# Last tokens' transposes inside the first gate and up products, last sums in token halves, delayed last step of the output norms

**Profile.** One profiled execution on the slowest core, in us unless ns is written; L12 is line 12 of the kernel. 1 busy time (PEld: TensorE's weight loads), 2 busy tenths in 40 slices (PEclk: granted clock), 3 DMA queues, 4 the chain that ended last, 5 costly groups with the idle time before them and its releaser, 6 DMA issues.

```text
span 629.5 us, 9280 instructions; the slowest of 8 cores (625.6 to 629.5 us)
## 1 busy us (share of the span) xinstructions
PE 594.1 (94%) x2776; PEld 271.6 (43%) x2832; DVE 426.7 (68%) x681; ACT 197.0 (31%) x368; POOL 382.0 (61%) x345
## 2 busy tenths in 40 slices
PE   3699999999979899999999999999999999999994
PEld 1244444455534344444444444444444444444442
DVE  1275933555867877777778777777777857886765
ACT  0244424466672222322322232232230013310243
POOL 9201999300004546999999999999813596624940
PEclk9999999999998999999999999999999999999998
DMA  8999261655410011134224224133431928865433
GB/s 99 163 170 268 94 223 36 201 201 189 147 51 0 2 67 68 35 125 139 75 105 160 77 84 157 50 113 133 165 130 51 317 101 300 300 218 207 179 134 135
DMA packets 28194, 86.08 MB, mean 137 GB/s; under 512 B 2416, under 2 KB 9584, under 8 KB 24816
## 3 DMA queue, kind: packets, MB, share of 16 engines
q1 hardware_dynamic: 19696, 54.54, 24.8%
q0 software_dynamic: 8448, 30.94, 19.0%
HBM read 60.82 MB, written 23.59 MB: 134 GB/s over the span
## 4 chain that ended last, share of the span: by engine, by line
PE 81%; DVE 5%; ACT 5%; issue 5%; DMA 3%; POOL 1%; DVEq 0%; ACTq 0%; POOLq 0%
PE P L550 44%; PE P L814 22%; PE P L299 8%; PE P L331 4%; DVE z L464 3%; DMA proj<-projT 3%; ACT junk L434 2%; PE P L263 1%; ACT lnst L435 1%; PE P L364 1%; PE P L446 1%; DVE xsum L189 1%; ACT lnst L437 0%; ACT junk L732 0%; POOL xf L80 0%
## 5 line engine op out<-in xcount | busy, mean ns | idle before, releaser
L550 PE MATMUL P<-x1t,ring 128*128 128x512 bf16 x751 | 181.3, 381 | 4.0 <-DVE ebuf L569 2.1
L550 PE MATMUL P<-xsum,ring 128*128 128x512 bf16 x565 | 140.5, 383 | 4.0 <-ACT x1t L505 3.4
L189 POOL TENSOR_TENSOR ring<-ring 128x512 bf16<-128x512 bf16 x120 | 135.1, 1158 | 13.1 <-DMA ring<-wgu 9.3
L550 PEld LDWEIGHTS P<-x1t,ring 128*128 128x128 bf16 x768 | 75.1, 98 | 94.8 <-issue 6.5
L611 POOL TENSOR_TENSOR hact<-wbuf,hact 128x512 bf16<-128x512 f32 x24 | 27.8, 1160 | 115.7 <-DVE wbuf L608 114.4
L189 POOL TENSOR_TENSOR stage<-stage 128x512 bf16<-128x512 bf16 x60 | 70.8, 1215 | 44.0 <-DMA stage<-wd 42.1
L550 PEld LDWEIGHTS P<-xsum,ring 128*128 128x128 bf16 x576 | 56.5, 98 | 72.6 <-issue 6.0
L814 PE MATMUL P<-tbuf,hact 128*128 128x512 bf16 x376 | 83.3, 379 | 0.4
L299 PE MATMUL P<-xf,proj 128*128 128x512 bf16 x252 | 58.3, 387 | 16.6 <-DMA proj<-projT 14.9
L814 PE MATMUL P<-tbuf,sbuf 128*128 128x512 bf16 x283 | 62.5, 379 | 0.3
L565 ACT ACTIVATE ebuf<-P 128x512 f32<-128x512 f32 x48 | 28.2, 588 | 100.0 <-PE P L550 100.0
(11 more groups left out here) (84 smaller groups left out, 690.2 us busy)
## 6 DMA issues: line engine op xcount, KB each, us to landing
tbuf<-t_hbm SPq DMA_DIRECT2D x14, 1536.0 KB, 8.3
ring<-wgu POOLq DMA_DIRECT2D x12, 1024.0 KB, 5.1
xtok_sb<-xtok SPq DMA_DIRECT2D x16, 512.0 KB, 3.6
t_hbm<-stage SPq DMA_DIRECT2D x8, 896.0 KB, 5.1
stage<-wd POOLq DMA_DIRECT2D x12, 512.0 KB, 3.6
xf<-xfm POOLq DMA_DIRECT2D x16, 256.0 KB, 25.4
x_hbm<-x1k SPq DMA_DIRECT2D x16, 256.0 KB, 2.0
xres<-x_hbm SPq DMA_DIRECT2D x16, 256.0 KB, 6.9
```

The lines of the kernel that those rows point to most:

```text
L189: out[o] = (p.mark(eng, lambda e, c=c: e.tensor_tensor(d[:, c:c + step], a[:, c:c + step], b[:, c:c + step], op), *toks, *behind),)
L550: fn = lambda e, dk=dk, lhsT=lhsT, rhs=rhs: e.matmul(bank(b), lhsT, rhs, start=(start and dk == 0), stop=(stop and dk == 3), skip_group_ch ...
```

**Old kernel.**

| what | us |
|---|---|
| time, median of 3 | 631.32 (630.61 to 654.95) |
| the profiled execution's own time | 631.02 |
| its span on the slowest core | 629.5 |
| spans of all cores | 625.6 to 629.5 |
| TensorE busy | 594.1 (94%) |
| VectorE busy | 426.7 (68%) |
| GpSimd busy | 382.0 (61%) |
| ScalarE busy | 197.0 (31%) |
| TensorE's share of the chain that ended last | 81% |

**Computes.**

```python
def _rfs(xw, ab, AB, gs):
    dot_products = einsum('...d,rd->...r', xw, ab[:, None] * gs)
    correction = (0.5 * sum(xw * xw, axis=-1))[..., None] * (ab * ab)
    return 1.0 / sqrt(1024) * AB * exp(dot_products - correction)

weights = _rfs(input_weights, xis, exp(xis), proj_matrix)   # (1024, 1024)
feats = _rfs(x, xis, exp(xis), proj_matrix)                 # x: (2, 8192, 1024)
x1 = layernorm(x + einsum('bsr,or->bso', feats, weights))
gate = einsum('bsd,hd->bsh', x1, w_gate / 127)              # (3072, 1024)
up = einsum('bsd,hd->bsh', x1, w_up / 127)
h = silu(gate) * up
out = layernorm(x1 + einsum('bsh,dh->bsd', h, w_down / 127))
```

**Patch.** Token group 14's transposes, and their copy, are listed inside unit 0's gate part, ahead of its last three products; group 15's inside the up part. The sums of the second half of the tokens are made for each half of the token columns apart (`x_half`), all on VectorE, at four places; before, three were on VectorE and two on GpSimd in pieces of 512 columns. In the down products the last step of each output norm (scale and store) is listed behind the following group's sums and statistics, and the very last group is scaled and stored in two halves, the second store from ScalarE's queue.

```diff
-        n = a.shape[-1]
-        step = 512 if eng == "gpsimd" else n
-        for c in range(0, n, step):
-            out[o] = (p.mark(eng, lambda e, c=c: e.tensor_tensor(
-                d[:, c:c + step], a[:, c:c + step], b[:, c:c + step], op), *toks, *behind),)
+        out[o] = (p.mark(eng, lambda e: e.tensor_tensor(d, a, b, op), *toks, *behind),)
...
+    def x_half(pr, h, which):
+
+        toks = tuple(t_x1t[8 * pr + 4 * t + 2 * h + m] for t in range(2) for m in range(2)) + (t_mm1,)
+        out = x_halves.setdefault((pr, h), {0: toks, 1: toks})
+        view = lambda i: x_block(pr, i).rearrange("p (dk n) -> p dk n", dk=4)[:, :, h * 256:(h + 1) * 256]
+        for o in which:
+            one_sum(out, o, view, toks, "vector")
+        if h == 1:
+            both = x_op.setdefault(pr, {0: out[0] + x_halves[pr, 0][0], 1: out[1] + x_halves[pr, 0][1]})
+            for o in which:
+                both[o] = out[o] + x_halves[pr, 0][o]
...
     for u, (n, pr) in enumerate(units):
-        gate_up(u, n, pr, 0, *(last_norm if u == 0 else ()))
         if u == 0:
-            turn(NM - 2, 6)
+            root, apply = last_norm
+            gate_up(u, n, pr, 0, root, lambda: (apply(), turn(NM - 2, 6)))
+            x_half(1, 0, (5, 3, 6))
+        else:
+            gate_up(u, n, pr, 0)
         if u == 1:
-            x_sum(1, 3)
-            x_sum(1, 4)
-        gate_up(u, n, pr, 1)
+            x_half(1, 1, (3, 4))
         if u == 0:
-            turn(NM - 1, 3)
-            x_sum(1, 5)
-            x_sum(1, 6, "gpsimd")
-            x_sum(1, 2, "gpsimd")
+            gate_up(u, n, pr, 1, None, lambda: turn(NM - 1, 3))
+            x_half(1, 0, (4, 2))
+            x_half(1, 1, (5,))
+        else:
+            gate_up(u, n, pr, 1)
+        if u == 1:
+            x_half(1, 1, (6, 2))
...
-        t_o = p.mark("vector", lambda e: e.tensor_scalar(z, z, col(6), col(9), OP.add, OP.mult), t_r, *read)
         i = 8 * pr + 4 * row + m
-        st_out[pr, row, m] = p.dma("sync", f"st{row}{m}", out_h[i * 128:(i + 1) * 128, :].rearrange("p (c n) -> p c n", c=2), z, t_o)
+
+        def apply():
+            t_o = p.mark("vector", lambda e: e.tensor_scalar(z, z, col(6), col(9), OP.add, OP.mult), t_r, *read)
+            st_out[pr, row, m] = p.dma("sync", f"st{row}{m}", out_h[i * 128:(i + 1) * 128, :].rearrange(
+                "p (c n) -> p c n", c=2), z, t_o)
+
+        def apply_halves():
+            toks = []
+            for c in range(2):
+                t_o = p.mark("vector", lambda e, c=c: e.tensor_scalar(
+                    z[:, c, :], z[:, c, :], col(6), col(9), OP.add, OP.mult), t_r, *read)
+                toks.append(p.dma("sync" if c == 0 else "scalar", f"st{row}{m}_{c}",
+                                  out_h[i * 128:(i + 1) * 128, c * 512:(c + 1) * 512], z[:, c, :], t_o))
+            st_out[pr, row, m], st_out["end"] = toks
+
+        to_apply.append(apply_halves if (pr, row, m) == (1, 1, 3) else apply)
...
+    def flush(n):
+        while len(to_apply) > n:
+            to_apply.pop(0)()
...
         elif k == 7:
...
             norm_out(pr, 0, m, q[11], q["q12"], 1, 0, q[22])
+            flush(1 if m < 3 else 0)
...
             norm_out(pr, 1, m, q[22], q["q21"], 0, 1)
+            flush(1 if m < 3 else 0)
```

More of the change, by code:

```diff
@@ L522, in x_sum @@
         one_sum(out, o, lambda i: x_block(pr, i), toks, eng)
+    def x_half(pr, h, which):
[8 more added lines that the diff above has]
+                both[o] = out[o] + x_halves[pr, 0][o]
+    x_halves = {}
     last_norm = []
@@ L750, in norm_out @@
         z = zrow(pr, row, m)
-        t_o = p.mark("vector", lambda e: e.tensor_scalar(z, z, col(6), col(9), OP.add, OP.mult), t_r, *read)
         i = 8 * pr + 4 * row + m
-        st_out[pr, row, m] = p.dma("sync", f"st{row}{m}", out_h[i * 128:(i + 1) * 128, :].rearrange("p (c n) -> p c n", c=2), z, t_o)
+        def apply():
[11 more added lines that the diff above has]
+        to_apply.append(apply_halves if (pr, row, m) == (1, 1, 3) else apply)
+    to_apply = []
+    def flush(n):
+        while len(to_apply) > n:
+            to_apply.pop(0)()
     def add(out, b, sc, other, acc, *tokens):
```

**Predicted.** The prediction took TensorE as the limit, through its waits and the slow clock after them. 4.7 us in the products plus 1.5 us at the end made 6.2 us off 631.3, so 625.1 us, range 622.0 to 628.8.

**Outcome.** The kernel needs nearly the same time, 0.31% less.

| what | before | after |
|---|---|---|
| time, median, us (8 runs each) | 632.17 | 629.71 |
| ratio of after to before, 95% interval | | 0.9969 (0.996 to 0.9979) |
| the profiled execution's own time, us | 631.02 | 628.51 |
| its span on the slowest core, us | 629.5 | 626.6 |
| first gate and up matmul to last matmul, median of the 8 cores, us | 444.77 | 443.78 |

The kernel is 0.31% faster, about 2.0 us; 6.2 us had been forecast. The table's medians hold all runs; two of the eight of before had a disturbed die, and the ratio leaves them out.

What follows compares the result with a forecast made beforehand.

Steps and rivals of the forecast that it cites:

- 4.7 us in the products: Gate and up products: gain kept after the old wait goes and new waits for VectorE's sums come, 4.7 us.
- 1.5 us at the end: End of the kernel: delaying the former tokens' last step lets the last sum start earlier, saving 1.5 us.
- 6.1 for the old wait: Start of gate and up products: TensorE's 3.38 us wait plus 2.7 us of slow clock, about 6.1 us.
- 1.2 that stays: Gate and up products: a wait of about 1.2 us remains for the second half's first copy, behind the SiLUs.
- 1.84: Gate and up products: an old TensorE wait of 1.84 us goes away with the change.
- 1.6 and 0.8: First two units: new waits of 1.6 and 0.8 us and some tenths, with VectorE the narrow place.
- The rival that it named as the strongest: Half sums take 1.1 us each, TensorE waits over 3 us, clock falls: about 633 us; no separate chance given.
- The wait for the PSUM bank: Start of gate and up products: copy queued ahead of the SiLUs frees the bank in time, removing the 3.38 us wait.
- the 2.7 us for the slow clock: After the 3.38 us wait: some 5.5 us of work at the slow pace would have taken half, 2.7 us.
- The price of the sums on VectorE: Second half of the tokens: ten half sums at 0.7 us, 7 us on VectorE against 5.5 before.
- its fall behind the sums: First two units: no clock loss counted behind the new waits; a fall only if TensorE waits over 3 us again.
- The tail: End of the kernel: delayed last step saves 1.5 us; halving saves some tenths, mostly eaten by the closer stores.

**Why the prediction was wrong.**

The forecast was 625.1 us, 6.2 us gained, in a range of 622.0 to 628.8. Measured were 629.71 us, above the range, and a gain of 0.31%, about 2.0 us. **Main cause:** moving the transposes shortened the stretch, the time from the first gate and up matmul to the last one, from 444.8 to 440.6 us (medians of the cores; measured with that part alone, 0.9949 of before, 0.9929 to 0.9968). The sums of the second token half, cut in halves and all put on VectorE, took 3.2 of these 4.2 us back: with the whole change it is 443.8 us. Three half sums, 3.12 us, stood ahead of one add, TensorE waited 2.05 us for that add where it waited 0.36 with the moved transposes alone, and on six of eight cores its clock fell once more, which cost 1.2 us. With those sums left out the wait and the fall are gone, and the stretch is 438.9 us on every core.

The forecast had two terms, 4.7 us in the products and 1.5 us at the end; 1.0 and 0.9 came. The 4.7 does not follow from its own parts either: 6.1 for the old wait, less 1.2 that stays, plus 1.84, less 1.6 and 0.8, is 4.3 us less some tenths. Of the 3.7 us missing in the products 1.0 is the clock's old loss taken too high and 1.2 its new fall; the new waits, 2.06, 0.75, 0.37 and 0.28 us on a core with a full clock against 1.6, 0.8 and some tenths, make under 1 us, and most of the rest is that faulty sum. The rival that it named as the strongest, half sums slowed by GpSimd and a clock that falls again, is what happened, in a smaller size than its 633 us.

- **The wait for the PSUM bank: right in kind, too large for most cores.** It was said that the ScalarE copy of the transposes, once ahead of the SiLUs, would free their bank in time, and that this wait cost 6.1 us with its slow clock. The wait of 3.38 us did go, and the wait of 1.2 us that was forecast in its place measured 1.23. But the 2.7 us for the slow clock in it were read from the slowest core. Before, the stretch was 443.1 us on the one core that kept its clock, 444.4 to 444.8 on five, and 445.8 and 446.0 on the last two. So the slow clock cost about 1.7 us on a usual core and 2.9 at most. The first wait of all, 0.76 us, fell to 0.32, which the text had not counted.

- **The price of the sums on VectorE: the step that failed.** The text took ten half sums at 0.7 us, 7 us against 5.5 before, and kept 4.7 us of gain in this part. Six of them took 0.68 or 0.69 us. The four others stood beside GpSimd's products of SiLU and up and took 0.80, 1.64, 0.80 and 1.46, so that all ten took 8.8 us. The forecast waits of 1.6 and 0.8 us behind them measured 2.05 and 0.26 (0.75 on the two cores with a full clock), with 0.37 and 0.28 besides. The slow clock that follows the first of them had been put at nothing. Moving the 1.64 us sum one place later only made the next one slow: two of them took 2.36 us, the wait was 1.45, and the stretch 442.4 us. The Trainium skill states in "SBUF — State Buffer", section "SBUF: two separate sides", that a VectorE operation with two SBUF inputs and a GpSimd operation that reads SBUF take a shared pair of ports in turn, each for its whole length. The trace agrees: the GpSimd product, 1.15 us elsewhere, took 1.59 us from 194.48 beside a half sum that had begun at 194.25, and the next half sum, queued at 194.97, ended only at 196.61, 0.54 us after that product.

- **The clock: its fall behind the sums was put at nothing.** The text let the clock fall only if TensorE waited over 3 us again, and gave that little weight. It fell after a wait of 2.05 us, on six of eight cores. The sixteen matmuls behind that wait took 5.14 us from 197.96 to 203.10; sixteen take 3.45 at full pace (1.72 to 1.73 for eight). That is 1.7 us, of which 1.2 is left at the end, 443.8 against 442.6 us on the two cores that kept their clock, since a slower TensorE waits less for the later sums. With the one half sum moved the wait was 1.45 us and the clock stayed up on all eight, which gave these 1.2 us back. Nor does a length of the wait decide it: with the moved transposes alone three cores waited 2.44 us and kept their clock.

- **The comparison that was not made.** The text never asked what the sums as they stood before, with GpSimd's share, would have cost once the transposes were moved. With the transposes moved and the sums as before, three on VectorE and two on GpSimd, VectorE had 1.34 + 1.22 + 2.18 = 4.7 us of sums on the traced core, and the waits behind them were 0.36 and 1.40 us. GpSimd had idled for 76 us up to that unit, and no wait of TensorE ended at it, though the third sum took 2.18 us beside GpSimd's sums, where a whole one takes 1.22 with GpSimd idle. Both parts of the new arrangement bear on this. The move off GpSimd gave VectorE four more half sums, 2.7 us at 0.68 each. The cut let GpSimd's product in between: ahead of the add that TensorE waited for, one whole sum took 1.34 us with a wait of 0.36, and as many elements in two half sums (the whole change with one half sum moved) took 2.36 us with a wait of 1.45. That is read from two kernels side by side; how much of the 3.2 us is the cut and how much the move was not tried apart.

- **The tail: mechanism right, size off.** Forecast were 1.5 us for delaying the last step, with the halves' tenths eaten by the stores. The last add did start 1.39 us earlier behind the last matmul, but the end came only 0.9 us earlier (7.25 us behind the last matmul, 8.13 before). The delayed store of the group before now runs right ahead of the last one: 1 MB in about 2.8 us at some 380 GB/s, where the last 512 KB had the engines for themselves. Storing the last group whole gave practically the same, 7.27 us; there the time from the last step to the end is 3.94 us, 3.44 before, which is the missing 0.5 us. No run took the earlier store away, so that it is this store that delays the last one is read from the transfers.

The two parts together: 1.0 us from the products and 0.9 from the tail, which is the 2.0 us measured.

**What to carry to other kernels.**

When a wait of the bottleneck engine is removed, look at once at what the next engine has queued for the same stretch: here VectorE had to make an add for every product, and three sums queued ahead of one add turned the gain into a new wait. Price an operation where it will stand, beside what another engine does there, and not by its undisturbed duration. Cutting it in two is not free in such a place: the other engine's operation can come in between the halves (2.36 us in place of 1.34 here). And before work is taken off an idle engine, measure the change without that part: here the simplest part of it was worth more in the products (4.2 us) than the whole (1.0 us).

**What was not expected of the hardware.**

The length of a single wait alone does not tell whether the clock falls. It fell after waits of 3.38 us (seven of eight cores before) and 2.05 us (six of eight, in each of two profiles), and did not after waits of 1.84 us (eight of eight before), 1.45, and even 2.44 us (three cores with the moved transposes alone). Ahead of the 2.05 us wait stood waits of 1.23 us (7.6 us earlier) and 0.37; ahead of the one of 2.44 the 1.23 lay 13.6 us back, with one of 0.36 in between; ahead of the 1.45 us wait, which left the clock up, stood the same 1.23 and 0.37. What TensorE has to do for its clock was not settled here. The same program on eight cores with the same data sizes lost between 0 and 2.9 us to it before the change, core by core.

A wait can be cheaper than it looks downstream: on the cores with the slow clock the later wait for a sum was 0.26 us, and 0.75 on those with the full clock.
